# The first half's values products ahead of the second half's transposes, in a fused attention and expert block

## What was changed

The list of units takes the first half's transposes, its four values products, then the same of the second half. VectorE walks an order of its own, LOW_ORDER, with all "x" units first, and makes the first half's low parts ahead of the second deviations and norm; the scale step (weigh) moves behind the second gather. ScalarE takes the second root behind the first half's high parts and rounds the query and key weights ahead of v4 and v6 instead of v0 and v3. TensorE runs 12 instead of 6 filler products (keep_warm) behind the first transposes, and those behind the last transposes go to another bank.

```diff
-        PREP = [("x", c, hf) for hf in range(2) for c in range(CC)] + [("v", t) for t in range(TT)] \
+        PREP = [u for hf in range(2) for u in [("x", c, hf) for c in range(CC)] + [("v", 4 * hf + t) for t in range(4)]] \
             + [("qk", b, hf) for b in (0, 1, 2) for hf in range(2)] + [("cw", hf) for hf in range(2)] \
...
+        LOW_ORDER = sorted((u for u in PREP if u[0] != "cw"), key=lambda u: u[0] != "x")
+
         def lows(i):
 
-            return sum(u[0] != "cw" for u in PREP[:i + 1])
+            return LOW_ORDER.index(PREP[i]) + 1
...
             nc.scalar.activation(wT[0][:, :, 2 * C:], wvr_raw[:, :, :], ACT.Copy).then_inc(wv_hi, 1)
-            act.wait_ge(var_done, 2)
-            nc.scalar.activation(root[:, 4:8], veps[:, 4:8], ACT.Sqrt).then_inc(root_done, 1)
...
-                if u in (("v", 0), ("v", 3)):
-                    c = u[1] // 3
+                if u in (("v", 4), ("v", 6)):
+                    c = u[1] // 2 - 2
                     act.wait_ge(weff_done, c + 1)
                     nc.scalar.activation(wT[0][:, c, 0:2 * C], act_t[c][:, :], ACT.Copy).then_inc(wqk_hi, 1)
...
+                if u == ("x", CC - 1, 0):
+                    act.wait_ge(var_done, 2)
+                    nc.scalar.activation(root[:, 4:8], veps[:, 4:8], ACT.Sqrt).then_inc(root_done, 1)
                 if u in FIRST_SPLITS:
                     split_expert(FIRST_SPLITS.index(u))
...
             norm(range(TT // 2))
-            weigh()
             chain(measure(3))
             gather(1)
-            deviations(1)
-            norm(range(TT // 2, TT))
-
-            for i, u in enumerate(PREP):
+            weigh()
+
+            for u in LOW_ORDER:
+                i = unit[u]
                 b = bank[i % 8]
-                if u[0] == "cw":
-                    continue
...
                 ins.then_inc(prep_lo, 1)
+                if u == ("x", CC - 1, 0):
+                    deviations(1)
+                    norm(range(TT // 2, TT))
...
-            def keep_warm(n):
+            def keep_warm(n, b=bank[7]):
...
                 if u == ("x", CC - 1, 0):
-                    keep_warm(6)
+                    keep_warm(12)
                 if i == LAST_X:
-                    keep_warm(3)
+                    pe.wait_ge(prep_lo, lows(i - 7))
+                    pe.wait_ge(prep_hi, i - 6)
+                    keep_warm(3, bank[(i + 1) % 8])
```

More of the change, by code:

```diff
@@ L980, in _ @@
         def _(pe):
-            def keep_warm(n):
+            def keep_warm(n, b=bank[7]):
                 for _ in range(n):
-                    nc.tensor.matmul(bank[7][:, :], warm[:, 0:P], warm[:, 0:HALF], start=True, stop=True)
+                    nc.tensor.matmul(b[:, :], warm[:, 0:P], warm[:, 0:HALF], start=True, stop=True)
             pe.wait_ge(warm_set, 1)
```

## The program it belongs to

```python
xn = _layernorm(x, axis=-1)                        # x: 1 x 1024 x 256
x = x + _L0_attn_ref(xn, ...) + _L0_ffn_ref(xn, ...)
# attention
fused = jnp.einsum('btc,fc->btf', x, W_attn)       # queries, keys, values
Qf = jnp.concatenate([ws * Q_std, Qf_low], axis=-1)
Kf = jnp.concatenate([ws * K_std, Kf_low], axis=-1)
out = _causal_attention(Qf, Kf, V)
# experts
router_in = norm_w * (xf * jax.lax.rsqrt(var + EPS)).astype(flat.dtype)
probs = jax.nn.softmax(router_in @ router_w.T, axis=-1)
topw, topi = jax.lax.top_k(probs, TOP_K)
a = jax.nn.silu(g) * u                             # g, u: gate and up products
expert_out = jnp.einsum('tef,efd->ted', a, down_w)
y = jnp.einsum('td,te->td', expert_out, cw) * SCALE    # cw: topw at topi
```

## Where the time went without the edit

| what | before |
| --- | --- |
| time of the profiled execution / its span | 253.56 us / 251.8 us |
| PE, DVE, ACT, POOL busy | 234.6, 174.9, 117.4, 122.7 us |
| granted TensorE clock, mean of the span | 0.986 |
| PE idle ahead of the second half's transposes at 14.57 | 2.38 us |
| values products (L1021) | 16.89 to 24.39 us |
| one of them, issue to issue, from 17.47 / from 19.83 | 0.22 / 0.12 us |
| first query product (L1008) | 24.23 us |
| first weight broadcast lands, first use (L477) | 42.19, 42.25 us |

### Its profile

The page is one execution under the profiler, slowest core; times in us unless marked ns, Lnnn a source line. Parts: engine busy times, 40 slices in busy tenths (PEclk is TensorE's granted clock), DMA queues, the critical chain, the costliest instruction groups (busy, mean ns, idle before and its releaser), DMA issues.

```text
span 251.8 us, 4029 instructions
## 1 busy us (share of the span) xinstructions
PE 234.6 (93%) x1359; PEld 157.1 (62%) x1359; DVE 174.9 (69%) x515; ACT 117.4 (47%) x239; POOL 122.7 (49%) x173
## 2 busy tenths in 40 slices
PE   7769999989899999999899999999999999999981
PEld 2359876778787878788755555545554453666541
DVE  2995764467777686887679998899988995116033
ACT  2147853320202213000366757567675678785830
POOL 8268972967686984844332600546005370263100
PEclk9979999999999999999999999999999999999997
DMA  6922049969750499510000002950000000001102
GB/s 202 405 85 105 3 78 231 268 134 129 129 168 1 95 146 138 124 47 0 3 1 0 0 8 27 150 82 1 7 3 0 0 3 7 0 3 49 35 3 85
DMA packets 6990, 18.59 MB, mean 74 GB/s; under 512 B 1708, under 2 KB 2220, under 8 KB 6068
## 3 DMA queue, kind: packets, MB, share of 16 engines
q1 hardware_dynamic: 6376, 17.60, 31.4%
q10 hardware_dynamic: 592, 0.71, 0.9%
HBM read 10.77 MB, written 1.08 MB: 47 GB/s over the span
## 4 chain that ended last, share of the span: by engine, by line
PE 40%; DVE 18%; POOL 16%; DMA 7%; issue 7%; ACT 5%; SPq 5%; DVEq 0%; ACTq 0%; POOLq 0%
PE banks L1128 12%; PE banks L1111 10%; PE banks L1039 6%; DMA cwb<-cw_scratch 5%; DVE banks L837 5%; POOL act_t L477 4%; DVE mx L832 4%; PE banks L1061 3%; ACT prob L637 3%; PE banks L1147 3%; SPq L329 3%; POOL gate_up_lo L460 3%; PE banks L1021 2%; DMA xs<-in_x 2%; PE banks L1073 2%
## 5 line engine op out<-in xcount | busy, mean ns | idle before, releaser
L637 ACT ACTIVATE prob<-banks 128x512 f32<-128x512 f32 (+2 forms) x160 | 76.9, 560 | 31.1 <-PE banks L1111 30.8
L1039 PE MATMUL banks<-k_stack,q_stack 128*128 128x512 f32 (+3 forms) x192 | 62.6, 358 | 3.3 <-DVE mx L837 1.9
L837 DVE CUSTOM_DVE_ANT_0 banks<-banks,mask_w 128x128 f32<-128x128 f32 (+3 forms) x128 | 59.4, 512 | 2.0 <-PE banks L1039 1.5
L499 POOL TENSOR_SCALAR_AFFINE_SELECT prob<-prob 128x256 f32<-128x256 f32 x64 | 25.3, 406 | 71.6 <-ACT prob L637 70.9
L1111 PE MATMUL banks<-q_stack,k_stack 128*128 128x512 f32 (+2 forms) x160 | 58.5, 404 | 0.0
L1111 PEld LDWEIGHTS banks<-q_stack,k_stack 128*128 128x128 f32 x160 | 28.6, 188 | 31.2 <-ACT prob L637 22.5
L832 DVE TENSOR_REDUCE mx<-banks 128x1 f32<-128x512 f32 x64 | 41.5, 682 | 5.0 <-PE banks L1039 4.9
L1039 PEld LDWEIGHTS banks<-k_stack,q_stack 128*128 128x128 f32 x192 | 34.7, 188 | 14.1 <-DVE mx L837 6.8
L1128 PE MATMUL banks<-prob,v_aug 128*32 128x512 f32 (+3 forms) x384 | 40.9, 497 | 1.5 <-ACT prob L637 1.1
L615 ACT ACTIVATE act_t<-banks 128x512 f32<-128x512 f32 x16 | 9.6, 598 | 48.6 <-PE banks L1061 48.4
L482 POOL TENSOR_TENSOR act_lo<-act_t,act_hi 128x512 fp32r<-128x512 f32 x15 | 19.3, 1287 | 21.3 <-DVE act_hi L820 21.3
(11 more groups left out here) (151 smaller groups left out, 334.6 us busy)
## 6 DMA issues: line engine op xcount, KB each, us to landing
cwb<-cw_scratch SPq DMA_DIRECT2D x16, 256.0 KB, 5.0
eraw<-in_w_exp SPq DMA_DIRECT2D x4, 768.0 KB, 7.2
q_stack<-qT_hi SPq DMA_DIRECT2D x16, 128.0 KB, 4.7
k_stack<-kT_hi SPq DMA_DIRECT2D x16, 128.0 KB, 4.8
xs<-in_x SPq DMA_DIRECT2D x1, 1024.0 KB, 4.8
q_stack<-qT_lo SPq DMA_DIRECT2D x8, 128.0 KB, 4.8
k_stack<-kT_lo SPq DMA_DIRECT2D x8, 128.0 KB, 6.5
xs<-in_x SPq DMA_DIRECT2D x3, 256.0 KB, 4.7
```

What stands on the lines that cost most here:

```text
L499: pool.affine_select(out=part, in_=part, compare_op=ALU.is_ge, fill=0.0, base=0, pattern=[[0, 2], [1, P]], channel_multiplier=-1).then_inc ...
L637: nc.scalar.activation(prob[n % 3][:, heads[0]:heads[-1] + 1, 0:w], STB[s % 4][:, 0:len(heads) * w].rearrange("p (h q) -> p h q", h=len(he ...
L837: ins = nc.vector.tensor_tensor_reduce(src, src, mask_w[:, HALF - w:HALF], 1.0, MASKED, ALU.add, ALU.max, mx[g % 2][:, piece, slot(hh), qt ...
L1039: ins = nc.tensor.matmul(max_bank(g, i)[:, j * wc:(j + 1) * wc], qst[g % 3][:, slot(hh), qt * P:(qt + 1) * P], kst[g % 3][:, hh // 2, k0:k ...
```

## A guess before measuring

The prediction took the chain of waits through GpSimd to SyncE's stack loads and first weight broadcast as the bound, not TensorE. GpSimd's path and the query products' both gain about 0.3 us: 253.9 - 0.3 = 253.6 us, range 252.5 to 254.7.

## Measured

The kernel now needs 0.51% more time.

The kernel after takes 254.85 us (median of 9 runs, 254.49 to 255.38) against 253.58 us before (252.93 to 254.34): a ratio of 1.0051, 95% interval 1.0035 to 1.0066. It is slower by 0.5%, 1.27 us. The profiled execution took 254.56 us, its span is 252.8 us (251.8 before).

The account below looks back on a forecast made before the run.

Parts of the forecast that it names:

- the scale step only swaps places: VectorE, ahead of the second norm: moving the scale step was taken as a mere swap, with no cost in the sum.
- the second norm at 14.75 us: VectorE: second norm starts near 14.75 instead of 14.11 us, behind two low parts (1.28 us), with 0.27 us idle gone.
- GpSimd's chain of work up to the stack loads was to gain 0.25 us: GpSimd: four memsets end near 24.0 us, so the expert split starts 0.25 us earlier and no more.
- its swapped weights do wait for the second norm: GpSimd: swapped weights wait for the second norm and start about 0.6 us later than at 15.57.
- the query products were to start at 23.9 us: TensorE: query products start near 23.9 us instead of 24.23.
- they wait for the rounding of the second half of the query and key weights: ScalarE makes this high part after expert 0's split, ending near 23.85 us; query products need the low part behind it.
- the gain of 0.3 us: Whole kernel: GpSimd's path and the query products' path each gain about 0.3 us, giving 253.6 us.
- The strongest way to slower that the prediction named: TensorE, idle about 1.4 us before query products, gets low clock: 1.2 to 1.6 us more, 255.2; slower by over 0.5%: 0.15.

## Afterwards

### Why the prediction was wrong

The prediction was 253.6 us, 0.3 us less than the 253.9 us then known for the kernel before; 254.85 was measured, 0.5% slower than the 253.58 us of the kernel before (ratio 1.0051, interval 1.0035 to 1.0066) and just above the predicted range of 252.5 to 254.7.

The step that failed is "the scale step only swaps places", for which the sum had no cost. VectorE's scale step, which makes the scales of the query and key weights, is four operations on 32 columns and two on 16, 1.2 us in all, and the change moves it behind the measurement of the second half of the tokens. By that VectorE reached the epsilon step, a 0.17 us operation that adds epsilon to that half's four variances, at 11.55 instead of 12.41 us. From 11.49 to 12.80 GpSimd makes the low part of the values weights, and VectorE's step ended only with it, after 1.28 us. This is the main cause: with the scale step put back in its old place, and everything else of the change kept, the step took 0.17 us again and the kernel 253.67 us, level with the kernel before (ratio 1.0007, interval 0.9993 to 1.0021). The kernel before with that swap alone took 255.12 us (ratio 1.0057). With GpSimd's operation left out instead, the step took 0.17 us in the swapped place; eight of those 12 runs took 253.30 to 254.44 us, and the other four 255.69 to 256.20, of which the one with a trace had TensorE's filler products at the low clock (0.50 from 12 to 14 us). The Trainium skill, "SBUF — State Buffer", section "Who interferes with whom", says that VectorE and GpSimd share one pair of ports under an exclusive lock, and that of a VectorE operation that needs it, a single-input one in a two-port mode among them, and a GpSimd operation, the second to issue is blocked until the first finishes. The trace agrees: the step started 0.06 us behind GpSimd's operation and ended 0.03 us behind its end. In which mode the step ran, no row shows.

How 1.1 us there became 1.2 us at the end (254.85 against 253.67): everything behind the second norm moved with it. I had the second norm at 14.75 us; it came at 15.96 with the change and at 14.78 with the scale step put back. 0.37 us of the change's figure lies before any of this, since the first norm already started at 9.06 instead of 8.69, behind an input transfer that the change doesn't touch. That 14.78 is so near to 14.75 is partly luck: the first norm of that trace started 0.30 us late too, at 8.99, and from norm to norm it took 5.79 us where the forecast had 14.75 - 8.69 = 6.06. The terms that the prediction states don't give 14.75 either: 14.11 + 1.28 - 0.27 is 15.12.

Where GpSimd's chain of work up to the stack loads was to gain 0.25 us: its swapped weights do wait for the second norm, as forecast, but they started 1.85 us later instead of 0.6. GpSimd had 0.83 us of idle time ahead of the first expert split in the kernel before; that was used up and the split started at 25.25 us, 1.0 us late. With the scale step put back it started at 24.06, where the prediction had 24.0.

Where the query products were to start at 23.9 us: they started at 25.45, and at 24.27 with the scale step put back, in the trace whose first norm is 0.30 us late. That they wait for the rounding of the second half of the query and key weights, which now stands behind expert 0's split on ScalarE, was right, and it is a real wait (0.72 us idle). With that rounding put ahead of the split, and nothing else, the query products started at 24.65, right behind the values products, but the kernel took 254.46 us, since GpSimd's memsets, late from the norm, then ended last, at 34.61.

What held: the first half's low parts ahead of the second norm cost little. They are 1.2 us, and the change saves 0.27 us of waiting for ScalarE's second root and 0.45 us of a step of the deviations that GpSimd held to 0.61 us in the kernel before. With the scale step put back, the distance of the two norms was 5.79 us against 5.42. What did not hold is the gain of 0.3 us. With the scale step put back the rest of the change is worth nothing measurable (the interval leaves room for a gain of 0.2 us), and GpSimd's split and the query products start about where they did, at 24.06 and 24.27 us against 24.25 and 24.23. Counted from the first norm, the query products, the first stack load and the first use of a weight broadcast are 0.2 to 0.3 us earlier in that one trace; whether the change gains this and loses it again further on stays open.

The strongest way to slower that the prediction named, the low clock behind a gap of 1.4 us ahead of the query products, didn't happen: the gap was 0.72 us and the granted clock 1.00 from 24 to 27 us. That its 255.2 us is near the measured time is luck. It was also priced by other products: 0.22 and 0.12 us are the steps of the values products at the low and the full clock, while the query products step by 0.23 us at a granted clock of 1.00 in the kernel before.

### What to carry to other kernels

A reorder on one engine moves its operations under other operations of another engine, even where no semaphore joins them. Before a "neutral" swap, lay VectorE's operations at their new times beside GpSimd's, and look at each short VectorE step that would start inside a long GpSimd operation. In the profile such a hold isn't an idle gap with a releaser: it shows as one operation that took 1.28 us where its twin took 0.17.

### What the runs showed of the hardware

VectorE was held by GpSimd's operations that read SBUF, but by far not in every one of its own operations. At 13.97 to 15.25 us of the kernel after the two low parts of the first half, with one input in PSUM, took their usual 1.28 us although GpSimd scaled weights from 14.20; the reading of statistics (0.74 us for two at 11.51, in the run with the scale step put back) and the gather (0.38 us at 12.29) weren't held under the same subtraction that held the epsilon step. A weight low part with two inputs in SBUF took 0.69 us at 24.61 under GpSimd's memsets, which read nothing, and 1.41 us at 24.47, in the run that left out GpSimd's subtraction, when GpSimd's expert split ran there. GpSimd was held in turn: its down split took 1.17 us behind that one instead of 0.73. The same section of the Trainium skill's "SBUF — State Buffer" states that a VectorE instruction with two SBUF inputs contends with a GpSimd instruction that reads SBUF and not with one that only writes it; the traces agree, with these 1.41 and 0.69 us.

TensorE's clock gained what the change had meant for it, off the path. Before, the granted clock was 0.58 from 16 to 18 us and 0.57 from 18 to 20, and values products followed each other at 0.22 us; after, it was 1.00 in every stretch from 9 to 27 us, with twelve fillers behind the first transposes, and they followed at 0.12. It isn't certain from run to run: in the run with ScalarE's rounding put ahead of the split, with the same twelve fillers, it was 0.60 from 11.0 to 13.9 us.
